# Softmax attention: the maxima's transfers on ScalarE's queue, and another layout of the values in DRAM

### What does this kernel compute?

```python
v = jnp.einsum("bsl,lm->bsm", kv_lat, W_vu).reshape(B, S, NH, HD)     # NH = 16 heads, HD = 16
scores = jnp.einsum("bqhd,bkhd->bhqk", qq, kk) * scale
scores = jnp.where(causal[None, None], scores, jnp.finfo(scores.dtype).min)
probs = jax.nn.softmax(scores, axis=-1)
y = jnp.einsum("bhqk,bkhd->bqhd", probs, v).reshape(B, S, H)
```

### What does the change do?

The three transfers of the maxima are taken out of SyncE's program and stand in ScalarE's, behind the copy that makes their data, which ScalarE now waits for. The values lie in DRAM as [batch, partition, group, row block, head, column], where they lay as [batch, row, head, column]; the tile `vs` takes the same order. The load of one group reads 4 KB in one piece per partition, where it read eight pieces of 512 bytes; the store writes 16 KB in one piece per partition, where it wrote eight pieces of 2 KB.

```diff
-    vs = sb("vs", [P, ST, MH, VW])
+    vs = sb("vs", [P, NG, ST, GH, VW])
...
-            sp.dma_start(v_dram[b].rearrange("(s t) d -> t s d", t=P), vs[:].rearrange("p s h m -> p s (h m)")).then_inc(v_out, DMA)
+            sp.dma_start(v_dram[b], vs[:].rearrange("p g s h m -> p (g s h m)")).then_inc(v_out, DMA)
...
-                nc.scalar.copy(vs[:, 4 * i:4 * i + 4, :, 0:MHD].rearrange("p s h m -> p (s h) m"),
-                               ring[(VAL0 + i) % 3][:].rearrange("p (a m) -> p a m", m=MHD)).then_inc(act_rel, 1)
+                nc.scalar.copy(vs[:, :, 4 * i:4 * i + 4, :, 0:MHD],
+                               ring[(VAL0 + i) % 3][:].rearrange("p (s g h m) -> p g s h m", s=4, g=NG, m=MHD)).then_inc(act_rel, 1)
...
-        sp.dma_start(vp[g][:], v_dram[b].rearrange("(i t) c -> t i c", t=P)[
-            :, :, g * GH * VW:(g + 1) * GH * VW]).then_inc(load_in[g], DMA)
+        sp.dma_start(vp[g][:], v_dram[b, :, g * ST * GH * VW:(g + 1) * ST * GH * VW].rearrange("t (i c) -> t i c", i=ST)).then_inc(load_in[g], DMA)
...
-        def store_maxima(b, g):
-
-            sp.wait_ge(mt_copied, at(b, g, 1, 2))
-            dst, src = qs[(g + 1) % NG], mt[(g + 1) % 2]
-            for part in range(3):
-                sp.dma_start(dst[QK_ROWS + part:QK_ROWS + part + 1].rearrange("p h (i t) -> p (h i) t", t=P),
-                             src[part * 32:(part + 1) * 32, :]).then_inc(m_in, DMA)
...
-        store_maxima(0, -1)
...
-            if not (last and g == NG - 1):
-                store_maxima(b, g)
...
             nc.scalar.copy(mt[par][:], psM[0:QK_ROWS, 0, 0:P]).then_inc(mt_copied, 1)
+            act.wait_ge(mt_copied, at(b, g, 1, 2))
+            for part in range(3):
+                act.dma_start(qs[(g + 1) % NG][QK_ROWS + part:QK_ROWS + part + 1].rearrange("p h (i t) -> p (h i) t", t=P),
+                              mt[par][part * 32:(part + 1) * 32, :]).then_inc(m_in, DMA)
```

More of the change, by code:

```diff
@@ L644, in gpsimd @@
         pool.wait_ge(const_ready, 7)
-        pool.memset(vs[:, :, :, MHD], 1.0).then_inc(const_ready, 1)
+        pool.memset(vs[:, :, :, :, MHD], 1.0).then_inc(const_ready, 1)
         pool.affine_select(out=ident[:], in_=ident[:], compare_op=ALU.not_equal, fill=1.0, base=0,
@@ L1988, in layer @@
     qp, kp = scratch("q_parts", [B, 3, D, S], BF16), scratch("k_parts", [B, 3, D, S], BF16)
-    v_rows = scratch("v_rows", [B, S, MH * VW])
+    v_rows = scratch("v_rows", [B, P, ST * MH * VW])
     y_cols = scratch("y_cols", [B, NH, NG, P, HALF])
```

### Where does the old version spend its time?

How to read it: one execution, slowest core, us unless ns; L and a number is a source line. 1 busy time by engine, 2 the same in 40 slices (tenths; PEclk the granted TensorE clock), 3 DMA queues, 4 the chain that set the end, 5 groups by cost and what they waited for, 6 DMA issues and landing times. The chain is left out here.

```text
span 1739.7 us, 27499 instructions
## 1 busy us (share of the span) xinstructions
PE 1494.4 (86%) x8921; PEld 996.4 (57%) x8921; DVE 1014.1 (58%) x1799; ACT 743.8 (43%) x1770; POOL 321.9 (19%) x399
## 2 busy tenths in 40 slices
PE   6999999999986485679999999994968858999993
PEld 5677777777765243234444444442336747888882
DVE  6546445455442478657777667663405555667776
ACT  3512421421410343046766756763744423455543
POOL 3100100100101243000000000000006647504336
PEclk9999999999988788579999999997989869999997
DMA  4000100100101375643534423473035503535424
GB/s 136 25 25 1 48 24 0 48 24 0 49 1 43 98 257 165 159 121 69 101 77 87 95 67 80 94 243 72 14 111 171 179 18 122 170 105 159 147 91 137
DMA packets 119471, 158.06 MB, mean 91 GB/s; under 512 B 14348, under 2 KB 92556, under 8 KB 116284
## 3 DMA queue, kind: packets, MB, share of 16 engines
q1 hardware_dynamic: 113212, 139.77, 27.9%
q0 software_dynamic: 6144, 16.79, 3.1%
HBM read 89.97 MB, written 66.06 MB: 90 GB/s over the span
## 5 line engine op out<-in xcount | busy, mean ns | idle before, releaser
L1050 DVE TENSOR_REDUCE sm_mx<-sm_psMax 128x2 f32<-128x1024 f32 (+3 forms) x384 | 354.3, 954 | 191.0 <-PE sm_psMax L1137 96.2
L1103 ACT ACTIVATE pt<-sm_psS 128x512 f32<-128x512 f32 (+3 forms) x768 | 328.1, 494 | 205.0 <-PE sm_psS L1195 163.7
L1192 PE MATMUL sm_psS<-sm_qs,sm_ks 99*128 99x512 bf16 (+3 forms) x768 | 215.8, 334 | 42.2 <-DMA sm_qs<-sm_mt 35.5
L1137 PE MATMUL sm_psMax<-sm_ks,sm_qs 96*128 96x512 bf16 (+3 forms) x768 | 218.2, 348 | 26.1 <-DMA sm_vp<-v_rows 20.6
L1192 PEld LDWEIGHTS sm_psS<-sm_qs,sm_ks 99*128 99x128 bf16 x768 | 69.4, 98 | 215.1 <-ACT pt L1103 133.0
L1178 PE MATMUL sm_psO<-pt,sm_vp 128*32 128x512 f32 (+3 forms) x1536 | 164.2, 500 | 3.2 <-ACT sm_yb L1089 2.3
L1137 PEld LDWEIGHTS sm_psMax<-sm_ks,sm_qs 96*128 96x128 bf16 x768 | 73.4, 102 | 84.0 <-issue 27.1
L463 PE MATMUL psX<-xs,kf 128*128 128x257 f32 x512 | 116.0, 380 | 0.0
L515 PE MATMUL psX<-kx,qf 128*128 128x256 f32 x512 | 115.9, 389 | 0.0
L515 PEld LDWEIGHTS psX<-kx,qf 128*128 128x128 f32 x512 | 100.2, 197 | 14.8
L1140 PE MATMUL sm_psMax<-sm_mask,sm_ident 128*128 128x128 bf16 x512 | 108.5, 230 | 0.0
(11 more groups left out here) (254 smaller groups left out, 2832.7 us busy)
## 6 DMA issues: line engine op xcount, KB each, us to landing
x_slots<-sm_clear SPq DMA_DIRECT2D x2, 4864.0 KB, 24.4
ex_xg<-x_slots SPq DMA_DIRECT2D x76, 128.0 KB, 2.1
y_slots<-ex_y_rows SPq DMA_DIRECT2D x76, 128.0 KB
v_rows<-lp_vs SPq DMA_DIRECT2D x4, 2048.0 KB, 10.9
sm_vp<-v_rows SPq DMA_DIRECT2D x16, 512.0 KB
y_cols<-sm_yb SPq DMA_DIRECT2D x32, 256.0 KB, 2.4
rt_yT<-y_cols SPq DMA_DIRECT2D x8, 1024.0 KB, 7.0
k_parts<-lp_part SPq DMA_DIRECT2D x24, 256.0 KB, 2.4
```

The source lines that it names most:

```text
L1050: dve.tensor_reduce(mx[par][:, part, i, 2 * jj:2 * jj + 2], psA[u % 2][:, :, 0:w], AX.X, ALU.max).then_inc(max_used, 1)
L1103: nc.scalar.activation(pt[:, k % 3, j, 0:n], psB[(k * GH + j) % 3][:, 0:n], ACT.Exp).then_inc(e_ready, 1)
L1137: last = pe.matmul(psA[u % 2][:, a, 0:w], q[0:QK_ROWS, j, i * P:(i + 1) * P], kk[0:QK_ROWS, j, part * HALF:part * HALF + w], start=True, s ...
L1192: done = pe.matmul(psB[(k * GH + j) % 3][:, 0:n], ks[g][:, j, i * P:(i + 1) * P], qs[g][:, j, q0:q0 + n], start=True, stop=not diagonal)
```

### How fast was the old version?

| what | value |
|---|---|
| median of 3 runs | 1742.63 us (1741.78 to 1742.89) |
| profiled execution | 1741.4 us, span 1739.7 us |
| TensorE matmul busy | 1494.4 us (86%) |
| VectorE busy | 1014.1 us (58%) |
| ScalarE busy | 743.8 us (43%) |
| `v_rows<-lp_vs`, 4 stores of 2048 KB | 10.9 us to landing (median) |
| `sm_qs<-sm_mt`, 48 transfers of 8 KB | 2.3 us from issue to landing (median) |
| first maxima copied, last group's maxima copied | 736.3 us and 1251.7 us (start) |

### Faster or slower?

The edit hardly moved the run time (-0.43%).

The changed kernel takes 1736.77 us (median of 7 runs, 1732.33 to 1738.47) against 1742.89 us (7 runs, 1741.78 to 1746.24) for the kernel before. The ratio is 0.9957, with a 95% interval of 0.9945 to 0.9969: about 6 us faster.

What follows compares the result with a forecast made beforehand. TensorE was taken to bound the attention stage, with waits on the maxima's transfers and a first load. Gains of 10.6 + 19 + 3 less 5 us of issues, about 28 us, gave 1715 us, range 1702 to 1728.

Steps and rivals of the forecast that it cites:

- The other side that the prediction named: Attention: transfers compete, first load gains nothing, each issue holds ScalarE and TensorE 1.85 us: 28 against 10.6 us, 1760 us; slower 0.04.
- The cost of the issues: Before each step's exponentials, ScalarE issues three transfers (1.85 us), about 0.8 exposed; 0.4 us counted for 14 groups, 5 us lost.
- The wait at the start: TensorE's first wait for the maxima, behind the projections' stores in SyncE's queue, should vanish: 10.6 us gained.
- The wait behind the clearing: Last batch's wait for maxima, 24.9 us: 19 us back, as TensorE meets load and y stores some 6 us late.
- The first load: The values' first load in a group, waited for 20.6 us, loses its 512-byte pieces and lands about 3 us earlier.

Runs made afterwards that it cites:

- ScalarE's queue alone: The kernel before with all maxima sent from ScalarE's queue and the values left in their old layout: 1733.74 us, ratio 0.9942.

### Why the prediction missed

The prediction was 1715 us, from four terms: 10.6 us and 19 us back from the two waits for the maxima, 3 us from a faster first load of the values, and 5 us lost to the issues on ScalarE. Measured were 1736.8 us. **The main cause: sending the transfers holds ScalarE, and behind it TensorE, in every group. This gives back most of what the two removed waits gain.** With only the two sets of three transfers that TensorE had waited for sent from ScalarE, and the other 14 on SyncE, the kernel took 1719.4 us: 23 us of gain, of which the 14 other sets take 17.3 back. All four terms came out worse than forecast, this one by most. The other side that the prediction named, every issue holding TensorE for its full 1.85 us, gave 28 us for 15 sets; the measured price lies between the two.

- **The cost of the issues (forecast 5 us, measured 17.3): the step that failed.** The reckoning took 1.85 us of issue, 1.06 us of slack on ScalarE, 0.8 us exposed, and half of that hidden by the three banks of scores. In the groups with a 1.8 us issue the exposed time is indeed near 0.9 us (idle time ahead of the exponentials 2.03 us, against 1.14 us with SyncE sending), but TensorE waits 0.55 us of it, and such groups last 32.2 us against 31.5 us. So the banks hid less than half. In five of the first seven groups the issue takes 2.3 to 2.7 us, and TensorE waits 0.9 to 1.3 us; why it takes longer there is open. The kernel before showed such issues too, on SyncE in its first three groups (2.4 to 2.7 us, the first of them below), where the reckoning took 1.85 us for all. Furthest off was a wait of 1.77 us in the step before the last group, where nothing is computed ahead. (The set behind the clearing is sent from ScalarE with only two sets there as well, so it is not among the 14; its issue takes 3.3 us, and TensorE waits 1.9 us.) Eleven groups from the first on became 10.6 us longer, 0.96 us each, where 0.4 us was counted. Part of the loss in the last batch goes with a lower granted clock, whose cause is open.

```profile
779.25 2.67 SPq L960 DMA_DIRECT2D sm_qs<-sm_mt  x3
```

- **The wait at the start (forecast 10.6 us gone, 7.9 gone): right in its mechanism.** It fell from 10.6 to 2.7 us. The transfers leave right behind the copy, but land in 3.7 to 7.4 us, the slowest after TensorE is through with its other work.
- **The wait behind the clearing (forecast 19 of 24.9 us back, 13.4 back): named rightly, too large.** The wait vanished, and TensorE met the store of y that stays behind the clearing (ScalarE may not copy the next y before it has landed), 7.3 us against the 6 us forecast. Left out was the issue itself, which the clearing stretches: 1.9 us of wait. With only the two sets on ScalarE, the stretch from the twelfth group to the last copy of y gained 13.4 us; the rest of the difference to 19 us is not traced to a wait. With the clearing moved behind the first group of the last batch, the changed kernel took 1726.1 us, 10.7 us less, and the waits for the copies of y fell from 9.6 to 2.3 us.
- **The first load (forecast 3 us, measured none): wrong.** The 3 us came from no row, and no run shows them. The wait was 20.6 us before and 21.7 us after, and 21.7 us with the new layout alone, which took 1742.9 us against 1742.4 us for the kernel before. The pieces did become larger; lines of the changed kernel's page with packets, bytes and queues:

```profile
DMA packets 101550, 158.05 MB, mean 91 GB/s; under 512 B 14348, under 2 KB 76172, under 8 KB 97852
...
q1 hardware_dynamic: 92988, 139.38, 26.9%
...
q10 hardware_dynamic: 2304, 0.40, 0.1%
```

The kernel before had 119471 packets; 101550 are 15% fewer, with the same bytes, and the first load was no faster. The larger pieces freed SyncE, which had been held 7 to 15 us at many stores of y behind the 512-byte loads, but with the layout alone TensorE still waited 35.3 us for the maxima (35.5 us before). The Trainium skill, "DMA: Bandwidth & Descriptors", section "Specifications", puts the least size for full rate at 512 B; the trace agrees: TensorE could start 22.2 us after the issue of the first load in 512-byte pieces, and 23.3 us after it in 4 KB pieces.

The new line for q10 is ScalarE's own queue. It is what removed the wait behind the clearing, and not the earlier issue: with the layout alone the maxima were issued 13 us sooner on SyncE, and TensorE waited 25.0 us as before (24.9 us). The Trainium skill, "DMA: Bandwidth & Descriptors", section "Issuing engines are not separate DMA queues", says that issuing from several engines only saves the sequencer's time, since all share the same 16 DMA engines and interleave. Here that does not hold for a small transfer behind a long backlog: behind the clearing and the load that follows it, the slowest of three transfers landed 19.1 us after its issue in SyncE's queue; in ScalarE's, with the clearing still under way, 6.1 us after it. The measurement decides.

### What carries over to other kernels?

A short transfer that waits behind a backlog in one engine's queue is worth a second queue, but only there: move those sends that someone waited for and leave the others, since each issue is paid by the engine that sends it. Count issues (here 0.5 to 1.5 us apiece) like instructions of that engine, and compare them with its slack in the very step, which here was 1.1 us and before the last group 0.3 us. Where one bulk transfer holds a queue, try it elsewhere in the order too: with the clearing behind the last batch's first group, the changed kernel gained another 10.7 us. Moving it in the kernel before, with every set still on SyncE, was not run, nor together with only two sets on ScalarE; so whether this backlog has to be gone around at all is open.

### What did the runs show of the hardware?

- The issue of a transfer grew while the DMA engines carried a bulk transfer: three issues on ScalarE took 1.81 us without and 3.28 us with the clearing (two transfers of 4864 KB) under way, and when the clearing moved, the long issue moved with it.
- A small transfer passes a backlog on another engine's queue: with the clearing under way, the three transfers on ScalarE landed within 6.1 us, at about 1177 us, and the clearing, issued 18 us before them on SyncE, at about 1182 us.
- A backlog can hold the engine that issues behind it: one store of y held SyncE for 14.8 us with the clearing and a load of 512-byte pieces ahead, and for 0.37 us at the same place with the load in 4 KB pieces. With a store of y straight behind the clearing, once the clearing was moved, SyncE was held 14.7 us again.
- Three microseconds of difference stay unexplained: the whole change took 1736.8 us and ScalarE's queue alone 1733.7 us, with overlapping intervals, and TensorE's granted clock in the last 33 to 40 us of the attention (0.91, 0.89, 1.00 and 1.00 in the whole change, ScalarE's queue alone, two sets on ScalarE, and the clearing later) follows none of the edits cleanly.
